# Eight first scores computed in the prologue, and another order for routing, gating and the last down products of the feed-forward

**Profiler page.** How to read it: one execution, slowest core, us unless ns; L and a number is a source line. 1 busy time by engine, 2 the same in 40 slices (tenths; PEclk the granted TensorE clock), 3 DMA queues, 4 the chain that set the end, 5 groups by cost and what they waited for, 6 DMA issues and landing times. The chain is left out here.

```text
span 1264.1 us, 17344 instructions
## 1 busy us (share of the span) xinstructions
PE 1216.8 (96%) x6120; PEld 759.2 (60%) x6120; DVE 743.2 (59%) x1371; ACT 537.8 (43%) x919; POOL 569.7 (45%) x429
## 2 busy tenths in 40 slices
PE   6997999999999999999998999999999999999997
PEld 3775554555555555554447888776656556668776
DVE  6646666666666666666777877752222132225987
ACT  3521555555555555555654545322222122222342
POOL 1131566666666666666751353461111111117771
PEclk8997999999999999999997999999999999999899
DMA  7622223332333222222425583419988789945550
GB/s 277 239 59 67 61 68 76 77 77 69 76 77 77 69 64 58 50 60 70 132 76 179 197 263 121 175 35 369 336 337 323 274 323 390 348 160 184 185 190 34
DMA packets 75837, 199.18 MB, mean 158 GB/s; under 512 B 22726, under 2 KB 31302, under 8 KB 70888
## 3 DMA queue, kind: packets, MB, share of 16 engines
q1 hardware_dynamic: 55928, 112.82, 29.3%
q0 software_dynamic: 19824, 85.26, 18.7%
HBM read 156.56 MB, written 41.16 MB: 156 GB/s over the span
## 5 line engine op out<-in xcount | busy, mean ns | idle before, releaser
L884 POOL TENSOR_TENSOR acc<-probs 128x1024 f32<-128x1024 f32 x126 | 298.3, 2386 | 186.9 <-PE ps_o L986 186.1
L1137 DVE TENSOR_REDUCE mx<-ps_s 128x1 f32<-128x512 f32 x496 | 308.4, 682 | 95.1 <-PE ps_s L936 93.5
L1093 ACT ACTIVATE probs<-ps_t 128x512 f32<-128x512 f32 x512 | 271.3, 599 | 153.1 <-PE ps_t L956 136.4
L936 PE MATMUL ps_s<-stack 96*128 96x512 f32 x496 | 207.4, 432 | 6.4 <-DVE part L1128 5.1
L956 PE MATMUL ps_t<-stack 98*128 98x512 f32 x512 | 207.8, 417 | 3.9 <-ACT probs L1093 3.0
L936 PEld LDWEIGHTS ps_s<-stack 96*128 96x128 f32 x496 | 92.7, 192 | 94.3 <-DVE mx L1137 52.3
L956 PEld LDWEIGHTS ps_t<-stack 98*128 98x128 f32 x512 | 96.8, 191 | 71.6 <-ACT probs L1093 41.6
L967 PE MATMUL ps_o<-probs,v_all 128*32 128x512 f32 x1024 | 136.4, 605 | 0.0
L2242 DVE TENSOR_TENSOR gu<-sil,ps_up 128x512 f32<-128x512 f32 x44 | 30.1, 684 | 130.1 <-PE ps_up L1762 107.1
L1638 POOL DMA_INDIRECT xe_d<-h,slot_i x64 | 72.0, 1125 | 60.3 <-DVE slot_i L2084 43.0
L1955 ACT ACTIVATE gu_h<-gu 128x512 fp32r<-128x512 f32 x44 | 27.8, 631 | 149.5 <-DVE gu L2242 149.5
(11 more groups left out here) (301 smaller groups left out, 1966.0 us busy)
## 6 DMA issues: line engine op xcount, KB each, us to landing
e_gu<-in_wgu POOLq DMA_DIRECT2D x15, 2816.0 KB, 10.4
ws_raw<-in_wsh SPq DMA_DIRECT2D x35, 768.0 KB, 5.9
stack<-part SPq DMA_DIRECT2D x176, 128.0 KB, 2.4
e_da<-in_wd_a POOLq DMA_DIRECT2D x16, 1024.0 KB, 6.4
e_db<-in_wd_b POOLq DMA_DIRECT2D x16, 384.0 KB, 7.8
x_sb<-in_x SPq DMA_DIRECT2D x16, 256.0 KB, 4.5
wm<-in_wmod SPq DMA_DIRECT2D x4, 1024.0 KB, 7.2
xe_d<-zero SPq DMA_DIRECT2D x16, 256.0 KB, 9.1
```

What stands on the lines that cost most here:

```text
L884: eng.tensor_tensor(acc[:, hd, :], old, new, ALU.add).then_inc(s_add[hd], 1)
L936: eng.matmul(bank(what), stack[u % SLOTS3][0:STACK, hd, qt * P:(qt + 1) * P], stack[u % SLOTS3][0:STACK, 2 + hd, cc * HALF:(cc + 1) * HALF ...
L1093: eng.activation(probs[:, (QT * u + kt) % RING, hd, cc * HALF:(cc + 1) * HALF], ps_t[tile % BANKS][:], ACT.Exp, scale=SCALE).then_inc(s_ex, 1)
L1137: eng.tensor_reduce(mx[:, u % 2, at, cc:cc + 1], bank(("S", u, m)), AX.X, ALU.max)\
```

**Timings so far.**

| | before |
|---|---|
| time, median of three runs | 1261.88 us (1261.22 to 1263.33) |
| the profiled execution: time; span | 1265.94 us; 1264.1 us |
| PE busy | 1216.8 us, 96% of the span |
| DVE busy | 743.2 us, 59% |
| POOL busy | 569.7 us, 45% |
| ACT busy | 537.8 us, 43% |

**Computes.**

```python
mod = (silu(c) @ wmod).reshape(2, 6, 1, 512)
sa, ca, ga, sb, cb, gb = (mod[:, n] for n in range(6))
ga, gb = (sign(g) * max(abs(g), 0.25) for g in (ga, gb))   # sign(0) = 1
h = layernorm(x) * (1 + ca) + sa
q, k, v = heads(h @ Wqkv.T)                                # 16 heads x 32, 2 batches
a = softmax(q @ k.T / sqrt(32)) @ v
x = x + ga * (a @ Wproj.T + bproj)
h = layernorm(x) * (1 + cb) + sb
probs = softmax(h @ Wr)                                    # 32 experts
topw, topi = top_k(probs, 4); topw /= sum(topw)
shared = silu(h @ Wsg) * (h @ Wsu) @ Wsd * sigmoid(h @ Wse)        # hidden 1408
# each expert takes its first 64 tokens, in order of the tokens
ye = (silu(xe @ Wg) * (xe @ Wu)) @ Wd                      # hidden 352
x = x + gb * (shared + sum of topw * ye over the token's experts)
```

**Change tried.** The first eight score tiles of pair 0 and their maxima move from attention into the prologue, four of them after the second and four after the third of the last four value tiles; ScalarE's queue takes four of the transfers of the first stack from GpSimd's. In the feed-forward pair 7 is routed at points 33 and 34 instead of 34 and 35 (its exponentials at 32 instead of 33), and pair 6's positions go from point 30 to 31. The gating of a finished group comes ahead of routing, experts and combination at its point, and the down product waits for each gated tile by itself. The last two columns' down products are interleaved by tile, and the last column's gated activations are made in two halves.

```diff
         ps_rest, ps_first, ps_modt, ps_v, ps_t = banks[0], banks[1], banks[2:4], banks[1:4], banks[4:8]
         ps_q = ps_t[0:2]
+        ps_early = [banks[6], banks[7], banks[4], banks[5]]
         part_h, part_l = part[:, 0], part[:, 1]
...
             eng.tensor_tensor(wqk_l[:, 1], wqk_raw[:, 1], wqk_h[:, 1].bitcast(F32), ALU.subtract).then_inc(s_ws, 1)
             eng.wait_ge(s_ph, 2)
-            for j in range(4):
-                for n in (0, 2) if j < 2 else (0, 1):
+            for j in range(2):
+                for n in (0, 2):
                     move_first(eng, 0, j, n, s_stk0)
...
                 mm.then_inc(s_proj, 1)
+            def early_scores(tiles):
+                eng.wait_ge(s_stk, 16 * 8)
+                eng.wait_ge(s_stk0, 16 * 4)
+                eng.wait_ge(s_hh, KT * GROUPS)
+                for m in tiles:
+                    qt, hd, cc = m // 4, m // 2 % 2, m % 2
+                    eng.wait_ge(s_used, 2 if m < 4 else 2 + (m - 4) + 1)
+                    eng.matmul(ps_early[m % 4][:], stack0[0:3 * HN, hd, qt * P:(qt + 1) * P],
+                               stack0[0:3 * HN, 2 + hd, cc * HALF:(cc + 1) * HALF], start=True, stop=True)\
+                        .then_inc(s_sc, 1)
+
             transposes(0)
...
                     for half in range(2):
                         first_proj(half)
+                    values(g, range(3, 4))
+                elif g == GROUPS - 1:
+                    values(g, range(2))
+                    early_scores(range(EARLY // 2))
+                    values(g, range(2, 3))
+                    early_scores(range(EARLY // 2, EARLY))
                     values(g, range(3, 4))
...
                             eng.activation(part_h[:, half * HALF:(half + 1) * HALF], ps_q[half][:], ACT.Copy)\
                                 .then_inc(s_ph, 1)
+                        eng.wait_ge(s_ph, 2)
+                        for j in range(2, 4):
+                            for n in (0, 1):
+                                move_first(eng, 0, j, n, s_stk)
                     if g >= 1:
...
                 eng.tensor_tensor(part_l[:, cols], ps_q[half][:], part_h[:, cols].bitcast(F32), ALU.subtract)\
                     .then_inc(s_used, 1)
+            for m in range(EARLY):
+                qt, hd, cc = m // 4, m // 2 % 2, m % 2
+                at = hd * (S // P) + qt
+                eng.wait_ge(s_sc, m + 1)
+                eng.tensor_reduce(mx[:, 0, at, cc:cc + 1], ps_early[m % 4][:], AX.X, ALU.max).then_inc(s_used, 1)
 def attention(nc, x, wqk, wproj, bproj, wr_se, wsh, mod_rows, sum_d, inv_d, ctx_t, ident, hth, htl, v_all,
-              wqk_h, wqk_l, part, stack0, first, late, ready):
+              wqk_h, wqk_l, part, stack0, mx, first, late, ready):
...
-            return 4 * (u + 1) if u < 2 else MOVES * (u + 1) - 16
+            return 4 * (u + 1) + 4 if u < 2 else MOVES * (u + 1) - 12
...
                     eng.wait_ge(s_stk, 16 * moved(u))
                     if u < 2:
-                        eng.wait_ge(s_stk0, 16 * 8 * (u + 1))
+                        eng.wait_ge(s_stk0, 16 * (4 + 8 * u))
                 ge(eng, s_used, freed[what])
...
             for m in range(TILES):
-                score(0, m)
+                if m >= EARLY:
+                    score(0, m)
                 if m in LEAD_P:
...
             eng.memset(ones[:], 1.0).then_inc(s_init, 1)
             for m in range(TILES):
-                maximum(0, m)
+                if m >= EARLY:
+                    maximum(0, m)
                 if m - LEAD_READ in LEAD_P:
...
     def first_route_at(g):
-        return [PR - 1] if g == TAIL else [PR - 2] if g == TAIL - 5 else [n for n in pairs_at(g, 12) if n < PR - 2]
+        return [PR - 1] if g == TAIL - 1 else [PR - 2] if g == TAIL - 5 else [n for n in pairs_at(g, 12) if n < PR - 2]
     def positions_at(g):
-        return [PR - 1] if g == TAIL + 1 else [PR - 2] if g == TAIL - 4 else [n for n in pairs_at(g, 14) if n < PR - 2]
+        return [PR - 1] if g == TAIL else [PR - 2] if g == TAIL - 3 else [n for n in pairs_at(g, 14) if n < PR - 2]
+
+    def exps_at(g):
+        return [PR - 1] if g == TAIL - 2 else [n for n in pairs_at(g, 9) if n < PR - 1] or ([0] if g == 0 else [])
...
                 if n == 0:
                     eng.wait_ge(s_x1, 4)
-                if j == 0:
-                    ge(eng, s_tmp, QC * c)
                 for q in range(QC):
+                    if j == 0 and c:
+                        eng.wait_ge(s_tmp, QC * (c - 1) + q + 1)
                     for m, (g, w) in enumerate(((gu_h, w_h), (gu_h, w_l), (gu_l, w_h))):
                         mm = eng.matmul(acc[q][:], g[:, n % 2, q * P:(q + 1) * P], w[:, SLOT[n], 2 * D:3 * D],
                                         start=(j == 0 and m == 0), stop=(j == FT - 1 and m == 2))
-                    if n == NS - 1:
+                mm.then_inc(s_dn, 1)
+
+            def last_downs():
+                eng.wait_ge(s_guh, NS - 1)
+                eng.wait_ge(s_gul, NS - 1)
+                for n, q in ((0, 0), (0, 1), (1, 0), (1, 1), (0, 2), (1, 2), (0, 3), (1, 3)):
+                    at = NS - 2 + n
+                    if n == 1:
+                        eng.wait_ge(s_guh, NS + q // 2)
+                        eng.wait_ge(s_gul, NS + q // 2)
+                    for m, (g, w) in enumerate(((gu_h, w_h), (gu_h, w_l), (gu_l, w_h))):
+                        mm = eng.matmul(acc[q][:], g[:, at % 2, q * P:(q + 1) * P], w[:, SLOT[at], 2 * D:3 * D],
+                                        start=False, stop=(n == 1 and m == 2))
+                    if n == 1:
                         mm.then_inc(s_dq, 1)
-                if n < NS - 1:
-                    mm.then_inc(s_dn, 1)
...
                 gate_up(n, 1)
                 point(PTS * n + 1)
-                if n >= 1:
+                if 1 <= n < NS - 1:
                     down(n - 1)
                 point(PTS * n + 2)
-            down(NS - 1)
+            last_downs()
...
                     if n >= 3:
                         split_ct(n, 1)
-                for n in pairs_at(g, 9) or ([0] if g == 0 else []):
+                for n in exps_at(g):
                     exps(n)
...
                 eng.activation(sil[:], ps_g[:], ACT.Silu).then_inc(s_sil, 1)
                 point(PTS * n)
-                eng.wait_ge(s_gu, n + 1)
                 ge(eng, s_dn, n - 1)
-                eng.activation(gu_h[:, n % 2], gu[:], ACT.Copy).then_inc(s_guh, 1)
+                for half in range(1 if n < NS - 1 else 2):
+                    cols = slice(0, HALF) if n < NS - 1 else slice(half * HALF // 2, (half + 1) * HALF // 2)
+                    eng.wait_ge(s_gu, n + 1 + half)
+                    eng.activation(gu_h[:, n % 2, cols], gu[:, cols], ACT.Copy).then_inc(s_guh, 1)
                 point(PTS * n + 1)
...
                     if n >= 2:
                         low(n, 1)
+                if g % (PTS * FT) == 2 and g > 2:
+                    add_shared(g // (PTS * FT) - 1)
                 for n in first_route_at(g):
...
                 for h in halves_at(g):
                     combine(h // 2, h % 2)
-                if g % (PTS * FT) == 2 and g > 2:
-                    add_shared(g // (PTS * FT) - 1)
                 if g % (PTS * FT) == 4 and g > 4:
...
                 ge(eng, s_guh, n)
                 ge(eng, s_gul, n)
-                eng.tensor_tensor(gu[:], sil[:], ps_u[:], ALU.mult).then_inc(s_gu, 1)
+                halves = [slice(0, HALF)] if n < NS - 1 else [slice(0, HALF // 2), slice(HALF // 2, HALF)]
+                for cols in halves:
+                    eng.tensor_tensor(gu[:, cols], sil[:, cols], ps_u[:, cols], ALU.mult).then_inc(s_gu, 1)
                 point(PTS * n + 1)
-                eng.wait_ge(s_guh, n + 1)
                 ge(eng, s_dn, n - 1)
-                eng.tensor_tensor(gu_l[:, n % 2], gu[:], gu_h[:, n % 2].bitcast(F32), ALU.subtract)\
-                    .then_inc(s_gul, 1)
+                for half, cols in enumerate(halves):
+                    eng.wait_ge(s_guh, n + 1 + half)
+                    eng.tensor_tensor(gu_l[:, n % 2, cols], gu[:, cols], gu_h[:, n % 2, cols].bitcast(F32), ALU.subtract)\
+                        .then_inc(s_gul, 1)
                 point(PTS * n + 2)
```

More of the change, by code:

```diff
@@ L193, in prologue_and_attention @@
                  ("w_loaded", "w_high_part", "w_split", "proj_done", "part_h_ready", "stack_loaded",
-                  "first_stack_high_loaded", "score_bank_read")}
-        prologue(nc, x, wqk, wv, c, wmod, mod_rows, xe_d, ident, hth, htl, v_all, wqk_h, wqk_l, part, stack0, first)
+                  "first_stack_high_loaded", "score_bank_read", "scores_ready")}
+        mx = sb("mx", [P, 2, 2 * (S // P), S // HALF])
+        prologue(nc, x, wqk, wv, c, wmod, mod_rows, xe_d, ident, hth, htl, v_all, wqk_h, wqk_l, part, stack0, mx, first)
```

(11 more changed lines are left out.)

**Estimate beforehand.** TensorE, busy for 96% of the span, was taken to bound the kernel. Four terms of 5, 4, 1.2 and 0.5 us sum to 10.7 us; with a little lost to VectorE, the forecast was 1252 us, range 1247.5 to 1258.

**Effect.** The edit hardly moved the run time (+0.27%).

The change made the kernel slower: 1264.8 us (median of 8, 1263.77 to 1267.15) against 1261.71 us (median of 8), a ratio of 1.0027 with a 95% interval of 1.0015 to 1.0039, or about 3.4 us. The profiled execution of the changed kernel took 1265.1 us with a span of 1263.3 us.

The account below looks back on a forecast made before the run.

Parts of the forecast that it names:

- Routing: Last pairs' routing before the first expert: earlier mask removes most of 3.5 us, earlier send covers 2.7 us; 5 us counted.
- Gated tiles: Third group's end: gating first frees up to 5.5 us of down-product wait and slow matmuls; 4 us counted.
- Last products: Kernel's end: gated halves and two tiles finished early start the last gating about 1.2 us sooner; four steps stay.
- First scores: Prologue and attention's opening: eight maxima move into the prologue, but its matmuls lengthen it; 0.5 us counted.
- The rival: Earlier routing and gating: VectorE stalls in order, gated columns come late, TensorE's slow stretch returns; 1265 us, slower given 0.04.

**Why the prediction was wrong.**

The forecast was 1252 us, from four gains of 10.7 us together; the kernel took 1264.8 us against 1261.7. **The main cause of the measured outcome is two side effects of the new order, in the middle of the feed-forward: a load of shared weights moved to the moment of the last scatter of tokens, which then landed 2.5 us later and held up the first expert, and one of the three moved gatings held up an expert's down product by 2.8 us. With the load held back, that gating put back and all else of the change left in, the kernel took 1255.3 us, 0.50% less than the kernel before (0.33% to 0.66%) instead of 0.27% more.** Holding the load back gives something of its own as well: the first expert's tokens, once sent, were loaded in 2.9 us instead of the 4.9 and 4.0 us in two traces of the kernel before. So the 0.50% is not the worth of the change freed of its side effects, and the kernel before with only that load held back was not run.

**Routing, 5 us counted.** The part that removes the waits for the mask was right: they are gone from the trace. What failed is "the send also starts one such block earlier, which just covers the 2.7 us" of wait for the first expert's tokens. That wait grew to 5.7 us. Of the 6.2 us gained ahead of it (3.5 us of waits for the mask and one block of 2.7 us) only 3.1 to 4.7 us could come through, because GpSimd issues the 24 scatters of the last three pairs one behind the other (31.6 us from the first to the last instead of 34.75 and 36.33 in two traces of the kernel before). And the last scatter then landed 5.7 us after GpSimd had finished issuing it instead of 3.2, as a load of 768 KB of weights on another queue started 0.14 us behind it instead of 1.8 us. Put in alone, the routing changed nothing that could be measured (0.9997 of the kernel before, 0.9981 to 1.0014). With that load also held back until the tokens were there, the scatter landed in 3.5 us and the kernel took 1256.3 us, 0.31% or 3.9 us less than before (0.11% to 0.51%). That is near the 5 us counted, but partly by luck: some of it comes from the quicker load of the tokens, which the forecast did not have. That the collision of the two transfers took much of the routing's gain is shown by this pair of runs; how much of the 3.9 us is the routing's own stays open.

The Trainium skill, "DMA: Bandwidth & Descriptors", section "Issuing engines are not separate DMA queues", says that transfers started by different engines run on the same 16 engines and interleave. The trace agrees: a scatter from GpSimd's queue took 2.5 us longer to land when a load on SyncE's queue started 0.14 us behind it instead of 1.8.

**Gated tiles, 4 us counted.** The step that failed is the wait itself: 2.8 us and a slow stretch at the third group's end were taken for time that would come off the end. There VectorE sets the pace (62.80 of 70 us busy from 1180 us on, 63.13 in the kernel before), so TensorE, let go earlier, waited 2.9 us for the low part of the next column's gated activations instead. With this gating put first, the time from the first expert to the end was 401.90 us against 402.2 to 402.5 in the kernel before, a gain of 0.3 to 0.6 us. The slow stretch was read from one trace: the 12 matmuls behind the wait took 5.46 us in it, but 4.43 us in a second trace of the same kernel, where VectorE's work and not this block was on the chain that ended last.

The step that was missing is that the edit moves three gatings and not one. At the second group's end nothing waited for it, and there it now stands ahead of VectorE's copy of an expert's hidden rows: TensorE waits 2.8 us for the copy once, in a stretch where TensorE is the bound. Columns that start 16.96 us apart there start 19.86 us apart once, and nothing behind gives that back. Put into the kernel before alone, this one move cost 0.38% (0.17% to 0.60%); taken out of the changed kernel alone, it brought it from 1264.8 to 1262.9 us. At the first group's end the wait for each tile by itself spared TensorE 0.4 us and brought the load of weights to 0.51 us behind the last scatter. Put in alone it cost 0.31% (0.14% to 0.47%), as much as the whole change, from a wait that the forecast did not weigh at all. In the changed kernel the load and the scatter come together as well, which the routing's new time does by itself, and with the second group's gating already put back, holding the load back took it from 1262.9 to 1255.3 us. That is more than the gating's 1.9 us, but it includes what the hold gives of its own, so which of the two causes is the larger is not shown.

**Last products, 1.2 us counted.** The mechanism held, the size was off: from the last silu (the activation of the last column) to the end of the span it took 13.9 us in the changed kernel and 14.4 us in both traces of the kernel before, a gain of 0.5 us. The first half of the last column is not ready when the products of the column before it are done, and TensorE waits 0.6 us more.

**First scores, 0.5 us counted.** Neither traces nor times show this term. VectorE packs the first pair's maxima at 113.13 us in the changed kernel, and at 113.68 and 113.07 us in two traces of the kernel before; put in alone, the part gave a ratio of 1.0001 (0.9988 to 1.0013), in which 0.5 us would be too few to be told.

**The rival** of the forecast, VectorE stalling in its order and columns coming late, for 1265 us, named the right engine for one of the two causes, the gating. That its time was nearly the measured one is luck, since the other cause, the load beside the scatter, is not in it. A slower time was given 4 chances in 100.

What stays open: the traces of the routing alone, of the wait by tile alone and of the changed kernel with the second group's gating put back are 1.9 to 2.6 us longer behind the first expert than the kernel before. Part of it is a longer stretch at the 1.2 GHz level right behind the wait for the tokens: with the routing alone TensorE's next 12 matmuls took 5.3 us against 4.3 and 4.5 in the kernel before. In the other two runs a block of 12 matmuls in the last stage also took 4.6 us instead of 3.0. These are single traces, and why the clock stayed low for longer in them is not shown. Nor do single traces resolve the 3.4 us by which the changed kernel is slower: from the first scatter of the last three pairs to the end the changed kernel took 446.9 us, two executions of the kernel before 445.4 and 447.5 us, and the changed kernel without both causes 440.1 us. The causes rest on the times of the parts and on the waits, not on one span.

**What to carry to other kernels.**

Before a wait of the bounding engine is counted as a gain, ask which engine sets the pace behind it: a wait in a stretch where another engine has hardly a gap only changes its place, as the 2.8 us did that came back as 2.9. An edit to a point that several stages share must be priced at each of them. And when an order moves, list the transfers whose start moves with it: a large prefetch that nobody waits for can land on a small transfer that everybody waits for; a wait that holds it back was worth about 4 us here (1260.8 to 1256.3 us with the routing alone, 3.5 us by the ratios to the kernel before). Read a slow stretch from more than one trace before it is counted.

**What the runs showed of the hardware that was not expected.**

- A start of a load of weights (2 x 768 KB follow each other) within 0.14 to 0.51 us of the start of a scatter's issue went with a landing of the scatter, as GpSimd's wait for it shows, of 5.5 to 6.0 us in five kernels; with the load 1.7 to 1.9 us behind it the landing stayed at 3.1 to 3.4 us in four. A shift of little more than a microsecond decides.
- With that load held back altogether, the last of 24 scatters in an unbroken queue landed in 3.54 and 4.10 us in two kernels, so the unbroken queue by itself explains 0.3 to 0.9 us of the later landing at most.
- The load of the first expert's tokens behind it took 3.0 and 2.9 us, from its issue to TensorE's start, with the load of weights held back, and 4.0 to 5.2 us in the nine traces in which the two ran together.
- The clock behind an idle wait of TensorE did not follow the length of the wait. From 2 to 6 us after the first product behind it, the granted clock was 0.50 after a wait of 6.41 us, 0.88 after 6.60, 0.72 after 1.86 (the kernel before), 0.88 after 2.49, and 1.00 after 2.97.
- Two profiled executions of the same kernel differed by 4.0 us in span, with the same waits of TensorE in both.
